# Attention row maxima: four of a unit's 64 PSUM tiles copied out by ScalarE and folded on GpSimd

## The diff under test

In each unit, the fourth tile (c = 3) of steps 1, 4, 7 and 10 of the maxima no longer goes to VectorE. ScalarE copies it from PSUM to SBUF after the four exponentials of the step and frees the bank. The four tiles are arranged to be the four key chunks of one query tile. GpSimd folds them elementwise, with a larger-of-two made of a subtraction, a maximum with zero and an addition: three folds at 512 columns, then one to 256 and one to 128. VectorE reduces the 128 columns left in one more small instruction, and the remaining partial maxima as before over 15 columns instead of 16. GpSimd's split of the weights is put between the folds of the first two units.

```diff
--- before.py
+++ after.py
@@ -104,6 +104,8 @@
         v_head = [sb(f"v_head{j}", [P, 2, KT, 2 * HD]) for j in range(NSTK)]
         probs = [sb(f"probs{n}", [P, S]) for n in range(NP)]
         o_head = [sb(f"o_head{j}", [P, 512]) for j in range(NOUT)]
+        max_copy = [sb(f"max_copy{i}", [P, 512]) for i in range(2)]
+        max_fold, max_gain = sb("max_fold", [P, 512]), sb("max_gain", [P, 512])
         max_part = [sb(f"max_part{i}", [P, KT, 4]) for i in range(NOUT)]
         neg_max = sb("neg_max", [P, KT])
         neg_hl = sb("neg_hl", [P, 2, KT])
@@ -191,6 +193,7 @@
         neg_stored = sems("neg_stored", NOUT)
         st_full, st_free = sems("st_full", NST), sems("st_free", NST)
         mx_full, mx_free = sems("mx_full", NMX), sems("mx_free", NMX)
+        folds, row_folded = sem("folds"), sem("row_folded")
         pv_done = sems("pv_done", NP)
         po_free = sems("po_free", NOUT)
         v_ready = sem("v_ready")
@@ -355,6 +358,21 @@
         def max_count(turn, n):
             return turn * (PERIOD * 4 * KT // NMX) + n // NMX
 
+        FOLDED = (1, 4, 7, 10)
+
+        def by_pool(tile, c):
+            return c == 3 and tile in FOLDED
+
+        BY_DVE = [(tile, c) for tile in range(KT) for c in (1, 3) if not by_pool(tile, c)]
+
+        def max_place(tile, c):
+
+            if c % 2 == 0:
+                return tile // 2, max_chunk(tile, c)
+            if by_pool(tile, c):
+                return KT // 2 - 1, FOLDED.index(tile)
+            return divmod(BY_DVE.index((tile, c)), 4)
+
         def exists(turn, j):
 
             return not isinstance(turn, int) or PERIOD * turn + j < NU
@@ -364,7 +382,7 @@
 
         @block.sync
         def _(sp):
-            for room in (*free, *mx_free, *st_free, *pv_done, *po_free, xnt_ready, lo_ready, y_ready, qs_ready):
+            for room in (*free, *mx_free, *st_free, *pv_done, *po_free, folds, xnt_ready, lo_ready, y_ready, qs_ready):
                 sp.sem_inc(room, OPEN)
             for room in (*x_stored, *parts_stored, *o_stored):
                 sp.sem_inc(room, OPEN_DMA)
@@ -625,7 +643,8 @@
                 n = max_number(u, tile, c)
                 pe.wait_ge(mx_free[n % NMX], max_count(turn, n) + OPEN)
                 rows = slice(64 * max_head(c), 64 * max_head(c) + ROWS)
-                q0, k0 = query_column(u) + tile // 2 * P, max_chunk(tile, c) * 512
+                q_tile, chunk = max_place(tile, c)
+                q0, k0 = query_column(u) + q_tile * P, chunk * 512
                 mm(psum[:, NST + n % NMX, :], q_stk[buffer(u)][rows, q0:q0 + P].bitcast(F32R),
                    k_stk[buffer(u)][rows, k0:k0 + 512].bitcast(F32R), start=True, stop=True).then_inc(mx_full[n % NMX], 1)
 
@@ -854,17 +873,29 @@
                 act.wait_ge(pv_done[NP - 1], turn * (PERIOD * KT // NP) + ((j + 1) * (KT // NP) + OPEN))
                 copy(o_head[j % 3][:, :], psum[:, 7, :]).then_inc(po_free[j % 3], 1)
 
+            def copy_maxima(turn, u, tile):
+
+                n, i = max_number(u, tile, 3), FOLDED.index(tile)
+                act.wait_ge(folds, turn * (PERIOD * 3) + (3 * u + i // 2 + OPEN))
+                act.wait_ge(mx_full[n % NMX], max_count(turn, n) + 1)
+                copy(max_copy[i % 2][:, :], psum[:, NST + n % NMX, :]).then_inc(mx_free[n % NMX], 1)
+
             def unit(turn, j):
                 for kt in range(KT):
                     if kt == 2 and j > 0:
                         copy_output(turn, j - 1)
                     for c in range(4):
                         exponentials(turn, j, kt, c)
+                    u, tile = max_tile(j, kt)
+                    if by_pool(tile, 3) and exists(turn, u):
+                        copy_maxima(turn, u, tile)
 
 
             def split_weight(name):
                 copy(w_hi[name][:, :, :].bitcast(F32R), w_whole[name][:, :, :]).then_inc(weight_hi, 1)
 
+            for tile in FOLDED:
+                copy_maxima(0, 0, tile)
             act.wait_ge(w2_in, 13 * 16)
             nc.scalar.activation(decay[:, :], col[:, 3, :], ACT.Tanh, scale=0.5).then_inc(tanh_alpha, 1)
             for name in ("out", "q", "k", "v", "o2"):
@@ -874,6 +905,8 @@
                 copy(dst[:, :, :], psum[:, 7, :].rearrange("p (j n) -> p j n", j=DT)).then_inc(w12_free, 1)
             act.wait_ge(w12_free, 2)
             split_weight("ffn")
+            for tile in FOLDED[:2]:
+                copy_maxima(0, 1, tile)
 
             run_units(act, unit)
             copy_output(LOOP, 3)
@@ -1047,7 +1080,8 @@
             def maxima(turn, g_off, tile, c):
                 n = max_number(g_off, tile, c)
                 dve.wait_ge(mx_full[n % NMX], max_count(turn, n) + 1)
-                row, chunk = KT // 2 * max_head(c) + tile // 2, max_chunk(tile, c)
+                q_tile, chunk = max_place(tile, c)
+                row = KT // 2 * max_head(c) + q_tile
                 v.tensor_reduce(max_part[g_off % 3][:, row, chunk:chunk + 1], psum[:, NST + n % NMX, :], AX.X, ALU.max)\
                     .then_inc(mx_free[n % NMX], 1)
 
@@ -1059,7 +1093,10 @@
                     end = max_number(g_off + 1, 0, 0)
                     for n in range(end - NMX, end):
                         dve.wait_ge(mx_free[n % NMX], max_count(turn, n) + (1 + OPEN))
-                    last = v.tensor_reduce(neg_max[:, :], max_part[g_off % 3][:, :, :], AX.X, ALU.max, negate=True)
+                    dve.wait_ge(row_folded, turn * PERIOD + (g_off + 1))
+                    v.tensor_reduce(neg_max[:, KT - 1:KT], max_fold[:, 0:128], AX.X, ALU.max, negate=True)
+                    last = v.tensor_reduce(neg_max[:, 0:KT - 1], max_part[g_off % 3][:, 0:KT - 1, :], AX.X, ALU.max,
+                                           negate=True)
                 else:
                     dve.wait_ge(shift_stage, count)
                 if stage == 1:
@@ -1072,7 +1109,8 @@
 
             def tile_maxima(turn, g_off, tile):
                 for c in range(4):
-                    maxima(turn, g_off, tile, c)
+                    if not by_pool(tile, c):
+                        maxima(turn, g_off, tile, c)
                     if tile == 0 and g_off > 0:
                         shift_rows(turn, g_off - 1, c)
 
@@ -1268,17 +1306,51 @@
                 g_.memset(v_head[j][:, :, :, HD:], 1.0)
             pool.drain().then_inc(ones_set, 1)
 
+            def larger(dst, one, two):
+
+                gain = max_gain[:, 0:dst.shape[-1]]
+                g_.tensor_tensor(gain, two, one, ALU.subtract)
+                pool.drain()
+                g_.tensor_scalar(gain, gain, 0.0, None, ALU.max)
+                pool.drain()
+                return g_.tensor_tensor(dst, one, gain, ALU.add)
+
+            def fold_maxima(turn, u, tile):
+
+                n, i = max_number(u, tile, 3), FOLDED.index(tile)
+                pool.wait_ge(mx_free[n % NMX], max_count(turn, n) + (1 + OPEN))
+                if i == 1 and u > 0:
+                    pool.wait_ge(shift_stage, turn * (PERIOD * 4) + (4 * (u - 1) + 1))
+                if i > 0:
+                    one = max_copy[0] if i == 1 else max_fold
+                    larger(max_fold[:, :], one[:, :], max_copy[i % 2][:, :]).then_inc(folds, 1)
+                    pool.drain()
+                if i == 3:
+                    larger(max_fold[:, 0:256], max_fold[:, 0:256], max_fold[:, 256:512])
+                    pool.drain()
+                    larger(max_fold[:, 0:128], max_fold[:, 0:128], max_fold[:, 128:256]).then_inc(row_folded, 1)
+
+            def low_weight(n, name):
+                pool.wait_ge(weight_hi, n + 1)
+                g_.tensor_tensor(w_lo[name][:, :, :].bitcast(F32R), w_whole[name][:, :, :], w_hi[name][:, :, :],
+                                 ALU.subtract).then_inc(weights_split, 1)
+
             def unit(turn, j):
                 if j % 2 == 0:
                     pool.wait_ge(po_free[j % 3], turn * (PERIOD // 3) + (j // 3 + OPEN))
                     g_.tensor_copy(v_head[buffer(j)][:, :, :, 0:HD],
                                    v_all[:, bass.ds(turn * PERIOD + j, 2), :, :]).then_inc(v_ready, 1)
-
-
+                for s in range(KT):
+                    u, tile = max_tile(j, s)
+                    if by_pool(tile, 3) and exists(turn, u):
+                        fold_maxima(turn, u, tile)
+
+            for tile in FOLDED:
+                fold_maxima(0, 0, tile)
             for n, name in enumerate(weight_shapes):
-                pool.wait_ge(weight_hi, n + 1)
-                g_.tensor_tensor(w_lo[name][:, :, :].bitcast(F32R), w_whole[name][:, :, :], w_hi[name][:, :, :],
-                                 ALU.subtract).then_inc(weights_split, 1)
+                low_weight(n, name)
+            for tile in FOLDED[:2]:
+                fold_maxima(0, 1, tile)
 
             run_units(pool, unit)
             end_phase(pool, 2)
```

## The program it belongs to

```python
# x: (4, 2048, 256)
xn = layernorm(x)
# layer 0: 16 heads of 16, softmax attention with rotary q and k, beside a gated feed-forward
scores = einsum('bhqd,bhkd->bhqk', q, k) / sqrt(16)
attn = softmax(scores, axis=-1)                 # needs the maximum of each row of scores
out = einsum('bhqk,bhkd->bhqd', attn, v) @ w_out.T + b_out
x = x + out + feed_forward(xn)
# layer 1: a linear recurrence over channels, and three chained products under a tanh
xn = layernorm(x)
x = x + recurrence_attention(xn) + tanh(xn @ weight @ aux1 @ aux2 + bias)
```

## Baseline

| what | value |
|---|---|
| time, median of 3 runs | 3881.92 us (3878.39 to 3884.11) |
| profiled execution, its own time | 3880.28 us |
| its span | 3878.5 us |
| busy over the span: PE / DVE / ACT / POOL | 3509.3 / 3478.2 / 2568.9 / 771.2 us |
| same, 1500 to 2300 us (attention) | 794.53 / 790.64 / 696.07 / 6.14 of 800 us |
| row-maximum reductions, L1051 | 4096, 2467.9 us busy, 671 ns each |
| exponentials, L848 | 4096, 2154.7 us busy, 598 ns each |

### One profiled run, no edit

One profiled execution on the slowest core, in us unless ns is written; L12 is line 12 of the kernel. 1 busy time (PEld: TensorE's weight loads), 2 busy tenths in 40 slices (PEclk: granted clock), 3 DMA queues, 4 the chain that ended last, 5 costly groups with the idle time before them and its releaser, 6 DMA issues.

```text
span 3878.5 us, 81535 instructions
## 1 busy us (share of the span) xinstructions
PE 3509.3 (90%) x29136; PEld 1859.0 (48%) x29136; DVE 3478.2 (90%) x6345; ACT 2568.9 (66%) x4746; POOL 771.2 (20%) x448
## 2 busy tenths in 40 slices
PE   6777869999999999999999999999999787777774
PEld 4555534444444444444444444444444366666664
DVE  6777759999999999999999999999999368888886
ACT  2222217888888888888888888888888733333332
POOL 5656530000000000000000000000000035555555
PEclk9888868999999999999999999999999989888997
DMA  4333341111211121112211121112111111111100
GB/s 133 103 108 98 93 98 16 27 22 23 36 25 22 22 35 26 22 23 30 31 22 23 26 35 22 23 22 39 22 23 22 40 53 44 45 44 45 44 33 22
DMA packets 91915, 159.12 MB, mean 41 GB/s; under 512 B 18568, under 2 KB 54664, under 8 KB 85120
## 3 DMA queue, kind: packets, MB, share of 16 engines
q1 hardware_dynamic: 91520, 153.86, 18.5%
HBM read 93.01 MB, written 60.82 MB: 40 GB/s over the span
## 4 chain that ended last, share of the span: by engine, by line
PE 70%; DVE 10%; issue 9%; POOL 6%; POOLq 2%; DMA 1%; DVEq 1%; ACT 1%; SPq 0%; ACTq 0%
PE psum L651 28%; PE psum L629 20%; PE psum L638 17%; POOL o L1329 2%; PE psum L557 2%; PE psum L566 2%; POOL o_lo L1299 1%; DVE r_sin L1019 1%; DVE x_mix L1001 1%; DVE nt L963 1%; DVE nt L965 1%; POOLq L1313 1%; POOLq L1311 1%; PE psum L540 1%; POOL a_raw L1289 1%
## 5 line engine op out<-in xcount | busy, mean ns | idle before, releaser
L1051 DVE TENSOR_REDUCE max_part<-psum 128x1 f32<-128x512 f32 x4096 | 2467.9, 671 | 52.0 <-PE psum L629 51.9
L848 ACT ACTIVATE probs<-psum 128x512 f32<-128x512 f32 x4096 | 2154.7, 598 | 323.4 <-PE psum L638 319.2
L629 PE MATMUL psum<-k_stk,q_stk 48*128 48x512 f32 x4096 | 1494.2, 457 | 42.3 <-DMA k_stk<-scratch_k 30.3
L638 PE MATMUL psum<-q_stk,k_stk 50*128 50x512 f32 x4096 | 1459.0, 451 | 0.0
L651 PE MATMUL psum<-probs,v_head 128*32 128x340 f32 (+3 forms) x16384 | 1207.1, 390 | 0.1
L629 PEld LDWEIGHTS psum<-k_stk,q_stk 48*128 48x128 f32 x4096 | 659.7, 187 | 574.5 <-issue 423.9
L638 PEld LDWEIGHTS psum<-q_stk,k_stk 50*128 50x128 f32 x4096 | 651.1, 185 | 433.3 <-ACT probs L848 386.3
L651 PEld LDWEIGHTS psum<-probs,v_head 128*32 128x32 f32 x16384 | 377.4, 109 | 462.8 <-issue 440.8
L1274 POOL COPY v_head<-v_all 128x512 f32 (+1 forms) x32 | 19.6, 614 | 2339.2 <-ACT o_head L776 2339.2
L776 ACT ACTIVATE parts<-r_cos 128x512 fp32r<-128x512 f32 x64 | 40.1, 626 | 283.9 <-POOL r_cos L1238 283.9
L540 PE MATMUL psum<-ident,xn 128*128 128x128 f32 x256 | 59.8, 407 | 168.0 <-DVE xn L981 167.7
(11 more groups left out here) (144 smaller groups left out, 3789.2 us busy)
## 6 DMA issues: line engine op xcount, KB each, us to landing
q_stk<-scratch_q SPq DMA_DIRECT2D x192, 128.0 KB, 5.9
k_stk<-scratch_k SPq DMA_DIRECT2D x192, 128.0 KB, 7.6
scratch_q<-parts SPq DMA_DIRECT2D x32, 512.0 KB, 3.6
scratch_k<-parts SPq DMA_DIRECT2D x32, 512.0 KB, 4.1
scratch_o<-o_head SPq DMA_DIRECT2D x256, 34.0 KB
x_in<-in_x SPq DMA_DIRECT2D x16, 512.0 KB, 3.9
scratch_x<-x_in SPq DMA_DIRECT2D x16, 512.0 KB, 2.9
a_raw<-scratch_o SPq DMA_DIRECT2D x32, 256.0 KB
```

The lines of the kernel that those rows point to most:

```text
L629: mm(psum[:, NST + n % NMX, :], q_stk[buffer(u)][rows, q0:q0 + P].bitcast(F32R), k_stk[buffer(u)][rows, k0:k0 + 512].bitcast(F32R), start= ...
L638: mm(psum[:, n % NST, :], k_stk[buffer(j)][rows, kt * P:(kt + 1) * P].bitcast(F32R), q_stk[buffer(j)][rows, q0:q0 + 512].bitcast(F32R), st ...
L848: nc.scalar.activation(probs[kt % NP][:, c * 512:(c + 1) * 512], psum[:, n % NST, :], ACT.Exp, scale=HD ** -0.5).then_inc(st_free[n % NST], 1)
L1051: v.tensor_reduce(max_part[g_off % 3][:, row, chunk:chunk + 1], psum[:, NST + n % NMX, :], AX.X, ALU.max)\
```

## Timing with the edit

Run time went up by 0.68%.

The changed kernel takes 3907.49 us, median of 4 runs (3905.20 to 3909.07), beside 3880.84 us for the kernel before on the same chip: a ratio of 1.0068, 95% interval 1.0050 to 1.0085. It is slower by 26.7 us. The span of the profiled execution grew from 3878.5 to 3906.3 us.

The account below looks back on a forecast made before the run. VectorE was taken to set the attention's pace, with ScalarE nearly even after the change; a unit falls 1.4 us to about 37.6 us, and 62 x 1.4 = 87 us less gives 3795 us, range 3748 to 3862.

Parts of the forecast that it names:

- the forecast's full saving on VectorE: Attention, 62 units: if VectorE stayed full, 2.2 us less in each, 136 us less in all, 3746 us.
- VectorE sets the pace; TensorE has room, since its weight loads wait: Attention, 1500 to 2000 us: VectorE busy 494.3 of 500 us; TensorE's weight loads wait 75.7 us for ScalarE, 20.0 for VectorE.
- The work taken off: VectorE, each unit: four reductions fewer, 2.41 us, one small one of about 0.2 us more; about 36.8 us needed.
- ScalarE's need: ScalarE, each unit: 64 exponentials at 0.526 us, plus 0.6, plus 2.1 for four copies, 36.4 us.
- The strongest way to the slower side: Attention: copies hold a maximum bank too long, 0.8 us each, 39.8 us a unit, 3930 us; chance of slower 0.10.
- GpSimd off the path: Attention: a fold takes 3.8 to 5.9 us, copies come about 7 us apart, so GpSimd holds nothing up.
- The start of the attention: Start of attention: some 3 us gained from fewer reductions, perhaps as much lost to the reordered weight split.

## Looking back

### Why the prediction was wrong

The forecast was 3795 us, 87 us less than before, with a range of 3748 to 3862; the changed kernel took 3907.49 us, 26.7 us more than before.

The main cause of the slower time: ScalarE's four new copies a unit hold up TensorE, above all the one that stands right ahead of ScalarE's copy of the output bank. The copies put alone into the kernel before, with VectorE's work, the maximum banks and GpSimd as they were, took it from 3883.08 to 3915.54 us; the whole change took it from 3880.84 to 3907.49 us; and the whole change with its third and fourth copy one step later took 3879.80 us, 27.7 us less than as made. The expected gain could not pay for this, because the kernel was hardly bound by VectorE: relieved of the four tiles with nothing added elsewhere, it took 3852.98 us, 30.1 us less and not the 136 us that the forecast's full saving on VectorE, 2.2 us in each of 62 units, comes to.

Point by point (a unit is one of the attention's 64 pieces and has 16 steps; lengths are medians):

- **"VectorE sets the pace; TensorE has room, since its weight loads wait" was the step that failed.** VectorE was indeed busy for 494 of 500 us and held TensorE up a little. But three limits lay almost on top of each other. A unit took 38.65 us; with all reductions over half of their columns 38.22 us; with the exponentials over half as well 36.88 us, though VectorE then idled 182 and ScalarE 215 of 500 us. So the room under VectorE was 0.43 us a unit, 1.1%, before the turn of the three score banks through ScalarE and TensorE's own order took over, and 1.3 us more before TensorE's order stood alone, with every bank free at least 0.4 us ahead of its matmul. The prediction counted on 2.2 us for VectorE alone and forecast 1.4 us of them. The 75.7 us for which weight loads waited on ScalarE were read as TensorE's room. They were not: a weight load runs ahead of the matmuls. The loads waited 87 us with VectorE's reductions halved, and still 40 us where no bank held the matmuls up.
- **The work taken off was sized somewhat too high.** Four reductions at 603 ns less one small one were expected to take 2.2 us off VectorE's unit. Its busy time per unit (700 to 2900 us) fell from 38.66 to 37.27 us, 1.4 us, and to 37.25 us where the same four tiles were cut and nothing else was done. The small reduction took 275 ns instead of 0.2 us, and the reductions became longer on average, 682 ns instead of 671. This size matters little beside the step above: what was wrong was to turn an engine's saved time into the kernel's.
- **ScalarE's need was added up, where its order mattered.** The prediction took 526 ns for each exponential, busy time over count, and reached 36.4 us a unit. In that figure an exponential behind a gap counts with its whole length of 598 ns. Back to back they start 493 or 477 ns apart: 2552 of the 4095 distances between starts in the kernel before are 475 to 495 ns. (The Trainium skill, "ScalarE: Activation LUTs", section "What ACT_TABLE_LOAD costs", has back-to-back activations overlap by about 93 ns; the trace is near it, with 598 - 493 = 105 and 598 - 477 = 121 ns.) So the 64 exponentials, the output copy and the four new copies of a unit needed some 69 x 0.49 = 34 us of the 38.65 us. ScalarE had even more room than was reckoned, and four copies of half a microsecond still cost 0.5 us a unit (39.16 against 38.65 us). It is not the total that counts, but that a copy comes between TensorE and the bank that it wants next. The copy at the end of step 1 delayed the output copy from 0.13 to 0.57 us behind the last matmul that writes the output bank, and TensorE's weighing matmuls waited 0.4 us for it: steps 2 and 3 together went from 4.84 to 5.31 us. The two copies at the ends of steps 4 and 14 cost 0.14 us each, through a score bank that the exponentials behind the copy freed later. The one at the end of step 11 fell where VectorE had been the slow one, and left a mere 0.06 us over the plain 4.78 us of two steps.
- **The strongest way to the slower side was named, with the wrong bank in it.** The prediction feared that copies behind the exponentials would keep a maximum bank too long and put 0.8 us on each of four. The maximum banks that ScalarE emptied were back 0.54 us or more before TensorE's next matmul on them began, and the copies cost as much where no maximum bank hung on them. The bank that hurt was the output's, with 0.47 us once, and then a score bank, with 0.14 us twice. The sum behind this fear does not follow from the forecast: 3.2 us on its 37.6 us a unit would be 40.8 us, and its 39.8 us come out only from 36.6 us, between what it reckoned for ScalarE and for VectorE.
- **GpSimd off the path: right.** A fold took 4.05 us (expected 3.8 to 5.9), and no engine's wait for it shows in the attention. It did not slow VectorE's reductions to speak of: back to back they started 603 ns apart on average with GpSimd busy and 600 ns with it idle. (The Trainium skill, "SBUF — State Buffer", section "Who interferes with whom", says that a reduction on trn2 never contends with GpSimd for their shared port; the trace agrees, by these 603 and 600 ns.)
- **The start of the attention: small, as said.** The first scores came 5.7 us earlier, and the first unit was 2.8 us longer (44.1 against 41.3 us).

The parts do not add up by themselves: relief alone takes 0.44 us off an ordinary unit and the copies alone put 0.51 on, which would leave 0.07; the change measures 0.42. The two touch the same place. Before, two steps took 4.78 us nearly everywhere, but steps 10-11 and 12-13, where VectorE has extra work, took 4.90 and 5.04. With the copies alone, these already fell to 4.78 and 4.84 us, the values of the changed kernel: while TensorE waits in steps 2 to 5, VectorE catches up. Once the copies are there, relieving VectorE has almost nothing left to give. That this catching up is the reason is argued from these numbers; no run separates it. The changed kernel's 39.07 against 39.16 us is the most that the relief then gave, as the copies of the run with copies alone were 30 ns longer each.

### What to carry to other kernels

An engine that is busy 99% of a stretch may still be worth only 1%: before moving work off it, cut its work in half in a throwaway kernel and see which period remains. Waits of weight loads are no measure of TensorE's room. And when work is moved to an engine with idle time, look not only at its total but at what stands right behind the new instruction in its order; here two of the four copies one step later were worth 28 us, the whole loss. By the lengths of the steps, most of that, 0.36 us a unit, came from the copy that no longer stood ahead of the output copy, and 0.11 from the other.

### What the runs showed of the hardware

- TensorE's order for two steps, 16 score matmuls in 8 pairs and 3 bursts of weighing, took 4.60 us at the least, at a granted clock of 0.99 to 1.00 (its 2.4 GHz level), with the work of VectorE and ScalarE halved. Behind a burst, the first and the second pair of scores started about 0.34 us apart, the second and the third 0.24 us.
- A matmul that waited for a score or maximum bank began 53 to 56 ns after the end of the exponential or reduction that freed it.
- The mean length of a 512-column reduction went from 671 ns to 682 to 685 ns in the changed kernel, with two copies moved, with the four tiles cut and with the copies alone, while back to back the reductions still started 598 ns apart in most cases. The length of an instruction changed and its pace hardly did; why is open.
- GpSimd's maximum with a constant, one input of 512 columns, took 1487 ns, more than the 1281 ns of a subtraction of two inputs of that size.
